# The shared part moved behind the prefix sums, throw-away products behind it, and the last gates put in batches on VectorE

## The diff under test

On TensorE, `prefix` and `earlier_of` of batches 2 and 3 and the counts come ahead of the shared part's products that stood before them, and nine products with the identity, whose result nobody reads, follow the last `shared_down`. VectorE sums three tiles (5, 6, 7) and TensorE five (0 to 4). All gates are on VectorE, in five batches, and there are five stores instead of eight; GpSimd has no gates. The last plane's four loads come in the order of batches 3, 2, 0, 1.

```diff
-SCALED = (0, 2, 4, 6)
-SUMMED = (1, 3, 5, 7)
+SCALED = (5, 6, 7)
+SUMMED = (0, 1, 2, 3, 4)
+LAST_ORDER = (3, 2, 0, 1)
 DIAGS = len(SUMMED) * TOPK
 SPIN = 8
+BRIDGE = 9
...
-                    for b in range(B):
+                    for b in LAST_ORDER:
                         sp.dma_start(contrib[:, k, NT * b:NT * b + NT, :], contrib_rows[k, b]).then_inc(last_loaded[b], 16)
...
-            for b in range(B):
-                sp.wait_ge(sum_gated, b + 1)
-                sp.dma_start(out_tiles[SUMMED[b]], res[:, SUMMED[b], :]).then_inc(stored, 16)
-                sp.wait_ge(acc_gated, b + 1)
-                sp.dma_start(out_tiles[SCALED[b]], res[:, SCALED[b], :]).then_inc(stored, 16)
-            sp.wait_ge(stored, 16 * TILES)
+            for i, (first, n) in enumerate(((6, 2), (5, 1), (4, 1), (0, 2), (2, 2))):
+                sp.wait_ge(out_ready, i + 1)
+                sp.dma_start(out_tiles[first:first + n].rearrange("n p d -> p n d"), res[:, first:first + n, :]).then_inc(stored, 16)
+            sp.wait_ge(stored, 16 * 5)
...
             shared_up(0)
-            spread_inverse(0)
             prefix(2)
             earlier_of(2)
+            spread_inverse(0)
             shared_up(1)
             tp_xn(3)
             logits_of(3)
-            spread_inverse(2)
-            shared_down(0)
             prefix(3)
             earlier_of(3)
             pe.wait_ge(earlier_ready, B)
             pe.matmul(counts_out, ones[:, :], earlier[:, B % 2, :], start=True, stop=True).then_inc(counts_mm, 1)
+            shared_down(0)
+            spread_inverse(2)
             shared_down(1)
             shared_up(2)
             shared_up(3)
             shared_down(2)
             shared_down(3)
+            for i in range(BRIDGE):
+                pe.matmul(b_sim[:, 0:D], ident[:, :], rows[:, 0, 0:D], start=True, stop=True)
...
-            for b in range(B):
-                add_plane(TOPK - 1, b)
-                dve.wait_ge(sum_mm, b + 1)
-                dve.tensor_tensor(res[:, SUMMED[b], :], (b_q, b_k, b_v, b_o)[b][:, 0:D], modB[:, b, 3, :],
-                                  ALU.mult).then_inc(sum_gated, 1)
+            def gate(first, n, src):
+                dve.tensor_tensor(res[:, first:first + n, :], src, modB[:, first // NT, 3, None, :].to_broadcast([P, n, D]),
+                                  ALU.mult).then_inc(out_ready, 1)
+
+            add_plane(TOPK - 1, 1)
+            add_plane(TOPK - 1, 2)
+            dve.wait_ge(acc_step, len(SCALED) * (TOPK - 1) + 2)
+            gate(6, 2, res[:, 6:8, :])
+            add_plane(TOPK - 1, 0)
+            dve.wait_ge(acc_step, len(SCALED) * TOPK)
+            gate(5, 1, res[:, 5:6, :])
+            dve.wait_ge(sum_mm, 1)
+            gate(4, 1, two(b_v)[:, 0:1, :])
+            dve.wait_ge(sum_mm, 3)
+            gate(0, 2, two(b_q))
+            dve.wait_ge(sum_mm, 5)
+            gate(2, 2, two(b_k))
...
-            for b in range(B):
-                pool.wait_ge(acc_step, len(SCALED) * (TOPK - 1) + b + 1)
-                pool.tensor_tensor(res[:, SCALED[b], :], res[:, SCALED[b], :], modB[:, b, 3, :], ALU.mult).then_inc(acc_gated, 1)
```

More of the change, by code:

```diff
@@ L182, in adaln_block @@
         diag = [xnT[:, :, :, :].rearrange("p b k t -> p (b k t)")[:, i * TOPK * P:(i + 1) * TOPK * P] for i in range(B)]
-        diag = [d.rearrange("p (k m) -> p k m", k=TOPK) for d in diag]
+        diag = [d.rearrange("p (k m) -> p k m", k=TOPK) for d in diag + [h_tok[:, 0:2, :].rearrange("p n d -> p (n d)")]]
         zeros = xin[:, :, :, :].rearrange("p r h n -> p (r h n)")
@@ L253, in adaln_block @@
         last_loaded = [sem(f"last_loaded{b}") for b in range(B)]
-        acc_step, sum_mm, sum_gated, acc_gated = sem("acc_step"), sem("sum_mm"), sem("sum_gated"), sem("acc_gated")
+        acc_step, sum_mm, out_ready = sem("acc_step"), sem("sum_mm"), sem("out_ready")
         stored = sem("stored")
@@ L741, in _, with total @@
             pe.wait_ge(eo_ready, E)
-            for i, n in enumerate(SUMMED):
-                pe.matmul((b_q, b_k, b_v, b_o)[i][:, 0:D], ident[:, :], res[:, n, :], start=True, stop=False)
+            def total(n):
+                return two((b_q, b_k, b_v)[n // NT])[:, n % NT, :]
+            for o, first, n in ((b_q, 0, 2), (b_k, 2, 2), (b_v, 4, 1)):
+                pe.matmul(two(o)[:, 0:n, :], ident[:, :], res[:, first:first + n, :], start=True, stop=False)
             for i in range(SPIN):
@@ L748, in _ @@
             pe.wait_ge(contrib_ready, 1)
[L749 to L758, removed]
+            for k in range(TOPK - 1):
+                pe.wait_ge(plane_loaded[k], 16)
+                for n in SUMMED:
+                    pe.matmul(total(n), diag[n][:, k, :], contrib[:, k, n, :], start=False, stop=False)
+            for n in (4, 0, 1, 2, 3):
+                pe.wait_ge(last_loaded[n // NT], 16)
+                pe.matmul(total(n), diag[n][:, TOPK - 1, :], contrib[:, TOPK - 1, n, :],
+                          start=False, stop=(n != 0 and n != 2)).then_inc(sum_mm, 1)
         @block.vector
@@ L895, in ungate @@
                 js = slice(NT * b, NT * b + NT)
-                dve.wait_ge(inverse_spread, b + 1)
+                dve.wait_ge(inverse_spread, 2 * (b // 2) + 2)
                 dve.wait_ge(centred_done, NT * b + NT)
@@ L1207, in diagonals @@
                 act_e.wait_ge(wts_ready, 1)
-                act_e.wait_ge(sh_mm, i + 1)
+                if i < B:
+                    act_e.wait_ge(sh_mm, i + 1)
+                else:
+                    act_e.wait_ge(base_ready, 1)
                 for k in range(TOPK):
@@ L1221, in _ @@
             shared_silu(3)
-            for i in range(1, B):
+            for i in range(1, len(SUMMED)):
                 diagonals(i)
```

## The computation

```python
h = _layernorm(x) * (1 + cb) + sb              # then rmsnorm: xn
topk_w, topk_ids = top_k(softmax(xn @ gate_w.T), 4)
pos = ...    # a (token, choice) pair's place among the pairs of its expert, in token order: prefix sums
buf[sorted_eid, pos] = xn[tok]                 # dispatch, at most C = 256 rows for an expert
eo = (silu(buf @ w1) * (buf @ w3)) @ w2        # 32 experts
routed = sum over the 4 choices of topk_w * eo[their slot]
shared = silu(xn @ shared_gate_w) * (xn @ shared_up_w) @ shared_down_w
out = x + gb * (h + routed + shared)
```

## Where the time went without the edit

| | us |
|---|---|
| median of three runs | 188.82 (188.15 to 188.9) |
| profiled execution, its own time | 187.6 |
| its span in the profile | 185.8 |
| PE (TensorE) busy | 151.2 (81%) |
| DVE (VectorE) busy | 111.4 (60%) |
| POOL (GpSimd) busy | 85.1 (46%) |
| ACT (ScalarE) busy | 66.9 (36%) |

### Its profile

One profiled execution on the slowest core, in us unless ns is written; L12 is line 12 of the kernel. 1 busy time (PEld: TensorE's weight loads), 2 busy tenths in 40 slices (PEclk: granted clock), 3 DMA queues, 4 the chain that ended last, 5 costly groups with the idle time before them and its releaser, 6 DMA issues.

```text
span 185.8 us, 3485 instructions
## 1 busy us (share of the span) xinstructions
PE 151.2 (81%) x898; PEld 125.4 (67%) x898; DVE 111.4 (60%) x370; ACT 66.9 (36%) x151; POOL 85.1 (46%) x104
## 2 busy tenths in 40 slices
PE   7998887888868569982399999999999899696800
PEld 5456776777656457861389989999999789484600
DVE  6246697297998580861115567666687778524740
ACT  4234327235341440791134434454554455000000
POOL 7100000007877787475004757777877765720230
PEclk9999999999999985999569999999999999999995
DMA  5999699999999999952789965755545431299460
GB/s 160 396 376 424 228 381 415 425 385 352 379 374 380 368 309 366 384 183 96 232 221 273 319 215 154 237 154 150 166 151 155 134 126 61 82 366 398 175 227 0
DMA packets 31276, 48.21 MB, mean 259 GB/s; under 512 B 3935, under 2 KB 26245, under 8 KB 29840
## 3 DMA queue, kind: packets, MB, share of 16 engines
q1 hardware_dynamic: 26896, 37.72, 59.9%
q0 software_dynamic: 3792, 8.53, 12.3%
q10 hardware_dynamic: 560, 1.59, 2.3%
HBM read 29.59 MB, written 20.20 MB: 268 GB/s over the span
## 4 chain that ended last, share of the span: by engine, by line
PE 55%; DMA 16%; DVE 8%; issue 7%; ACT 4%; POOL 3%; SPq 1%; POOLq 1%; DVEq 0%; ACTq 0%
PE bank L689 18%; PE bank L700 10%; PE bank L674 6%; DMA contrib<-sb_eo,sb_back_i 5%; DMA sb_modB<-mod_rows 4%; DMA sb_weights<-contrib 3%; POOL slots L1287 2%; PE bank L554 2%; PE bank L547 2%; PE bank L476 2%; DMA mod_rows<-sb_mod 2%; PE bank L517 2%; DMA sb_xin<-slots 1%; DMA slots<-sb_rows,sb_slot_i 1%; PE bank L755 1%
## 5 line engine op out<-in xcount | busy, mean ns | idle before, releaser
L1375 POOL DMA_INDIRECT contrib<-sb_eo,sb_back_i x47 | 45.7, 973 | 31.2 <-DVE sb_back_i L1029 18.8
L1287 POOL DMA_INDIRECT slots<-sb_rows,sb_slot_i x32 | 32.5, 1015 | 49.1 <-issue 46.2
L689 PE MATMUL bank<-sb_xT,sb_weights 128*128 128x128 f32 (+3 forms) x256 | 39.6, 299 | 0.9 <-DVE sb_act L1034 0.5
L689 PEld LDWEIGHTS bank<-sb_xT,sb_weights 128*128 128x128 f32 x256 | 35.1, 195 | 2.2 <-issue 2.0
L1229 ACT ACTIVATE sb_xT<-bank 128x512 f32<-128x512 f32 x32 | 19.1, 597 | 25.4 <-PE bank L674 25.4
L700 PE MATMUL bank<-sb_weights,sb_act 128*128 128x256 f32 x94 | 25.9, 383 | 0.7 <-DVE sb_act L1034 0.6
L1034 DVE TENSOR_TENSOR sb_act<-sb_g_act,bank 128x256 f32<-128x256 f32 x32 | 13.5, 421 | 18.9 <-ACT sb_g_act L1234 18.0
L1039 DVE COPY sb_eo<-bank 128x512 f32<-128x512 f32 x32 | 21.8, 680 | 0.0
L674 PE MATMUL bank<-sb_ident,sb_xin 128*128 128x128 f32 x94 | 16.3, 287 | 6.4 <-DMA sb_xin<-slots 6.4
L674 PEld LDWEIGHTS bank<-sb_ident,sb_xin 128*128 128x128 f32 x94 | 13.0, 149 | 9.7 <-issue 6.8
L1234 ACT ACTIVATE sb_g_act<-bank 128x256 f32<-128x256 f32 x32 | 12.3, 384 | 17.5 <-PE bank L689 16.7
(11 more groups left out here) (151 smaller groups left out, 234.3 us busy)
## 6 DMA issues: line engine op xcount, KB each, us to landing
slots<-sb_xin SPq DMA_DIRECT2D x8, 1056.0 KB, 11.5
sb_weights<-in_L_ffn_w_dram SPq DMA_DIRECT2D x32, 256.0 KB, 5.3
sb_xin<-slots SPq DMA_DIRECT2D x16, 264.0 KB, 3.7
sb_weights<-in_L_ffn_w_dram SPq DMA_DIRECT2D x32, 128.0 KB, 6.0
sb_weights<-contrib SPq DMA_DIRECT2D x3, 1024.0 KB, 5.8
sb_xin<-slots SPq DMA_DIRECT2D x16, 132.0 KB, 2.3
sb_modB<-mod_rows SPq DMA_DIRECT2D x4, 512.0 KB, 13.3
sb_res<-in_L_attn_x_dram SPq DMA_DIRECT2D x4, 256.0 KB, 8.9
```

The costliest lines, as they stand in the source:

```text
L689: mm = pe.matmul(two((b_q, b_k)[u % 2])[:, i, 0:width], w13_sb[:, e, k, i * I:(i + 1) * I], xT[:, u % 2, k, 0:width], start=(k == 0), stop ...
L1287: pool.indirect_dma_start(slots_dram, bass.IndirectOffsetOnAxis(ap=slot_i[:, j, k:k + 1], axis=0), rows[:, j, :], None, bounds_check=E * C ...
L1375: pool.indirect_dma_start(contrib_dram, bass.IndirectOffsetOnAxis(ap=back_i[:, r, h:h + 1], axis=0), eo[:, r, h, :], None, bounds_check=la ...
```

## Timing with the edit

The changed kernel takes 178.95 us (median of four runs, 178.23 to 179.66), the kernel before 188.54 us beside it.

What follows compares the result with a forecast made beforehand. The prediction held that the experts can't begin before GpSimd's last scatter has landed. It summed 188.8 - 2.6 - 1.9 - 0.3 = 184.0 us and named 184.2, for a bridge ending a little late, with a range of 182.6 to 186.3.

Steps and rivals of the forecast that it cites:

- The scatters gain 2.6 us: GpSimd's scatters before the experts: earlier prefix sums remove about 2.6 of the 2.88 us wait for batch 3's slot numbers.
- The clock gives back 1.9 us: Experts' start on TensorE: the first 4 us, at half clock before, should run at full clock, saving about 1.9 us.
- The nine products end just as the rows land: TensorE between shared part and experts: throw-away products take 4.1 us at most, ending near 88.5 us as first rows land.
- The fear that a low clock would make them late: Shared part and bridge: waits drop TensorE's clock, nine products take 8 us, experts begin some 2 us later; 190.5 us, slower 0.03.
- The two gains reach the end: Experts to kernel end: TensorE is busy throughout the experts, so the scatter and clock gains should both reach the end.
- The end gains 0.3 us: Kernel end: GpSimd's gates leave the path, but VectorE's added work, four more products and a larger last store leave 0.3 us.

## Afterwards

### Why the prediction was right or wrong

The forecast was 184.2 us, with a range of 182.6 to 186.3, as a sum of 2.6 us from earlier scatters, 1.9 us from the clock and 0.3 us at the end. Measured were 178.95 us against 188.54. The direction held, and so did the first two terms, with 2.7 and 2.0 us in the profiles. The last one, the 0.3 us at the end, was wrong by a factor of fifteen: the end gave 4.5 us.

The main cause of the outcome, and of the miss, is the DRAIN, an instruction that the trace records at the end of each engine's program; here it is GpSimd's. Taken off the end, it gave 4.3 us by the profiles, more than any other part. It took 6.5 to 7.3 us in every profile, and all engines leave together, behind the last of them. In the kernel before GpSimd stood in wait for its last gates, its DRAIN began at 178.3 us, and it held the end to 185.8, 4.7 us after SyncE had passed its wait for the stores at 181.1. With all gates on VectorE the DRAIN began at 164.2 and was over at 170.8, before the last sums, and the end came 0.4 us behind SyncE's wait. It is shown from both sides. The kernel before, with nothing but its four GpSimd gates moved to VectorE, took 185.22 us, 3.7 less. The changed kernel, with nothing but a late wait added at the end of GpSimd's program, took 184.44 us, 5.5 more by the medians and 4.6 by the ratios to the kernel before, and in its profile 4.7 us pass again between SyncE's wait and the end.

Point by point:

- *The scatters gain 2.6 us.* Right, and if anything too low. With the prefix sums ahead of the shared part, GpSimd went from batch 2 to batch 3 without its wait of 2.88 us, and first to last scatter took 40.90 us instead of 43.64, 2.7 less. With the old order put back alone it waited 3.38 us, the scatters took 44.06 us, and the kernel 184.79 us, with 3.0 us more in the experts as well, whose start fell to half clock. The kernel before with its gates on VectorE needed 44.76 us for the scatters, so the gain lay between 2.7 and 3.9 us.
- *The clock gives back 1.9 us.* Right in the experts' stage, and not shown in the whole time. The stage took 68.04 us instead of 70.08, and without the nine products 70.12. The granted clock at the experts' start was 1.00 with them and 0.50 without, the two levels of 2.4 and 1.2 GHz. The Trainium skill, page "TensorE: Matmul & The Clock Gate", Part 1, has the gate at half or full rate and nothing between, and the trace agrees: the experts' first 4 us are at 0.50 before and at 1.00 after the change, and a value between, such as 0.86 for 74 to 78 us of the changed kernel, belongs to a stretch in which the clock rises (0.50 up to 75 us, 1.00 from 76 us on). In the whole time the nine products brought 1.05 us by the medians and 0.5 by the ratios, whose intervals overlap.
- *The nine products end just as the rows land.* Right to 1 us in the profile of the changed kernel, where 1.02 us of idle time was left. The fear that a low clock would make them late came half true: in the profile of the kernel with the late wait, half clock lasted in the shared part until about 80.5 us instead of 75, and the experts' first product came at 91.45 instead of 89.58 after the same last scatter. The nine products themselves ran at full clock there (4.05 us, not 8). It cost 1.9 us of start, not enough to make the kernel slower.
- *The two gains reach the end.* Right. TensorE was busy for 59.4 of the 61 us from 96 to 157 us, in the experts, and no later stretch took anything back.
- *The end gains 0.3 us.* The wrong step. I counted the last gate's 0.5 us lag and the slowed additions, in other words the work up to the last store, and took what follows for fixed. Up to SyncE's wait the gain was indeed small: from the first product of the final sums it took 19.9 us before and 19.7 after, and 18.9 to 19.2 in three other kernels with the new end, so 0.2 to 1.0 us. But the 6.1 us between the last store's issue and the end of the span were more than the 2.0 us that a store took to land, and I didn't ask what the other 4 were. The chain of waits of the kernel before did end with GpSimd's queue, at the line that encloses the program, and the last slice of its page was empty on every engine and the DMA queues.

The Trainium skill, page "VectorE: DVE Perf Modes", section "The DRAIN you can't avoid", tells of DRAINs of about 12 ns on all five engines, from the instruction sequences around a kernel. Of those that close the engines' programs here, SyncE's are such (12 and 13 ns). GpSimd's is not, at 6,528 to 7,313 ns, and here the measurement decides.

### What to carry to other kernels

Account for the time between the last store's landing and the end of the span: if it is more than a few tenths of a us (it was 0.4 where nothing held it up, and 4.7 where the DRAIN did), look at which engine leaves its program last, and let GpSimd finish its own some 7 us before the rest, even if VectorE has to take over its work. When an engine feeds another whose work is a fixed train (here 32 scatters at 1.28 us), put what the train needs ahead of everything that only fills time. Let throw-away products reach close to the next work: with a gap of 1.02 us they held TensorE's clock, and with one of 2.76 us they did not, in one profile each. They delay that work when what stands before them is late (by 1.9 us, where half clock had held up the shared part), so their number is a bet on what comes before them.

### What the runs showed of the hardware

- GpSimd's DRAIN at the end of its program took 7.3 us where it began together with a gate of 0.72 us, so 6.6 us behind the gate, 6.6 us where it began 4.3 us after the last scatter's instruction (164.2 against 159.9 us), and 6.5 us behind a bare wait at 177.0 us, when the loads that wait for the last scatters had been issued since 168 us; SyncE's took 0.01 us, ScalarE's 0.41, VectorE's 0.7 to 2.0 and TensorE's 0.7 to 2.1. Whether a program without indirect DMAs has it too was not tried.
- The clock's fall can come late and then hurts more: with the old order and the nine products, TensorE was idle for only 2.76 us, the half clock fell on the experts' first 6.5 us, and their stage took 71.08 us, 1.0 more than with 6.38 us of idle time and no such products.
- The two additions on VectorE that began while a gate on GpSimd had 0.5 us or more to go took 0.82 and 0.83 us before, and one that began 0.1 us ahead of a gate's end took 0.47 us; with the gates on VectorE the same additions took 0.47 to 0.48 us.
